# Moving the embedding gathers from behind the first layer norm's power to behind the second one's

### What is the reference?

```python
x = emb[inp]                                   # (64, 128, 256), table of 8000 rows
q, k, v = x @ Wq.T + bq, x @ Wk.T + bk, x @ Wv.T + bv
attn = softmax(q @ k.T / 4)                    # per sequence and head
h = (attn @ v) @ Wo.T + bo
n = layernorm(h)                               # (h - mean) / sqrt(var + 1e-5)
h = h + sigmoid(n @ gate_w.T + gate_b) * scan(n @ B_w.T @ C_w.T, sigmoid(log_decay))
h = h + layernorm(h) @ sign(weight).T
```

### What was edited?

In each turn GpSimd's program takes its parts in another order. Before: the two copies of indices, the first power, the gathers, the second power. After: the first power, the copies of indices, the second power, the gathers. The waits inside the copies move with them.

```diff
             def turn(t, par):
-                copy_ids(t + 2, par)
                 if exists(t - 2):
                     await_event(pool, dve_ve1, 1, t - 2, 1)
                     await_event(pool, dve_xn1, 2, t - 3, 2)
                     nc.gpsimd.tensor_tensor(rs1[:], ve1[:], neg_half[:], ALU.pow).then_inc(rs1_done, 1)
-                gather(t + 2, par)
+                copy_ids(t + 2, par)
                 if exists(t - 3):
                     await_event(pool, dve_ve2, 1, t - 3, 1)
                     await_event(pool, dve_xn2, 2, t - 4, 2)
                     nc.gpsimd.tensor_tensor(rs2[:], ve2[:], neg_half[:], ALU.pow).then_inc(rs2_done, 1)
+                gather(t + 2, par)
                 if isinstance(t, int) and t < 0:
```

### What did one profiled run look like?

How to read it: one execution, slowest core, us unless ns; L and a number is a source line. 1 busy time by engine, 2 the same in 40 slices (tenths; PEclk the granted TensorE clock), 3 DMA queues, 4 the chain that set the end, 5 groups by cost and what they waited for, 6 DMA issues and landing times.

```text
span 819.8 us, 21108 instructions
## 1 busy us (share of the span) xinstructions
PE 730.1 (89%) x7047; PEld 649.4 (79%) x7047; DVE 583.9 (71%) x1307; ACT 582.6 (71%) x1643; POOL 131.0 (16%) x205
## 2 busy tenths in 40 slices
PE   1378999999999999999999999999999999999964
PEld 0367888888898888888888888888888888889754
DVE  5345677877777778777777787777777777777763
ACT  2178887777778777777778777787777777788710
POOL 7110111111110111111101111111011111100110
PEclk9889999999999999999999999999999999999986
DMA  4222223223322331233223312332233123322000
GB/s 130 90 91 78 91 92 104 64 76 96 104 93 93 96 102 57 72 102 102 90 90 102 102 58 73 100 102 90 90 102 102 54 74 102 100 93 85 20 14 26
DMA packets 56015, 69.67 MB, mean 85 GB/s; under 512 B 6768, under 2 KB 41648, under 8 KB 55984
## 3 DMA queue, kind: packets, MB, share of 16 engines
q1 hardware_dynamic: 52048, 60.48, 21.5%
q0 software_dynamic: 3072, 8.39, 4.4%
q10 hardware_dynamic: 864, 0.40, 0.2%
HBM read 10.52 MB, written 8.39 MB: 23 GB/s over the span
## 4 chain that ended last, share of the span: by engine, by line
PE 59%; issue 14%; ACT 9%; DVE 7%; another core or an unknown queue 4%; DMA 2%; SPq 2%; POOL 1%; ACTq 1%; POOLq 0%; DVEq 0%
PE ps_g L624 33%; PE ps_t L696 9%; PE ps_c L624 7%; ACT probs L338 5%; PE ps_s L624 5%; PE ps_g L673 3%; DVE xTl L494 2%; DVE neg_max L486 2%; PE ps_g L722 2%; ACT xTh L364 2%; ACT probsT L347 1%; SPq L234 1%; DMA q_stack<-q_low 1%; DVE raw L452 1%
## 5 line engine op out<-in xcount | busy, mean ns | idle before, releaser
L338 ACT ACTIVATE probs<-ps_s,neg_max 128x128 f32<-128x128 f32 x1024 | 295.4, 386 | 80.1 <-DVE neg_max L486 80.1
L486 DVE TENSOR_REDUCE neg_max<-ps_s 128x4 f32<-128x512 f32 x256 | 176.2, 689 | 139.4 <-PE ps_s L624 136.4
L347 ACT COPY probsT<-ps_t 128x512 f32<-128x512 f32 x256 | 153.1, 598 | 49.9 <-PE ps_t L696 49.2
L696 PE MATMUL ps_t<-ident,probs 128*128 128x128 f32 x1024 | 154.6, 274 | 5.0 <-ACT probsT L347 4.9
L624 PE MATMUL ps_s<-k_stack,q_stack 128*128 128x256 f32 x512 | 124.3, 325 | 7.6 <-DMA q_stack<-q_low 7.5
L696 PEld LDWEIGHTS ps_t<-ident,probs 128*128 128x128 f32 x1024 | 119.6, 141 | 6.8 <-ACT probs L338 3.4
L286 POOL TENSOR_TENSOR rs<-ve,neg_half 128x2 f32<-128x2 f32 x32 | 22.1, 691 | 442.9 <-DVE ve L513 442.9
L624 PEld LDWEIGHTS ps_s<-k_stack,q_stack 128*128 128x128 f32 x512 | 78.1, 193 | 8.5 <-DMA q_stack<-q_low 8.5
L624 PE MATMUL ps_c<-probsT,v_aug 128*32 128x128 f32 x2048 | 83.1, 280 | 0.3 <-ACT probsT L347 0.3
L277 POOL DMA_INDIRECT x_emb<-in_emb,id_col x64 | 65.4, 1022 | 37.5 <-PE ps_g L673 21.7
L357 ACT COPY ctx_raw<-ps_c 128x512 f32<-128x512 f32 x64 | 38.3, 598 | 44.6 <-remote 37.0
(11 more groups left out here) (120 smaller groups left out, 1814.9 us busy)
## 6 DMA issues: line engine op xcount, KB each, us to landing
k_stack<-k_high SPq DMA_DIRECT2D x128, 128.0 KB, 2.4
q_stack<-q_high SPq DMA_DIRECT2D x64, 256.0 KB, 2.5
k_stack<-k_low SPq DMA_DIRECT2D x64, 128.0 KB, 2.4
q_stack<-q_low SPq DMA_DIRECT2D x32, 256.0 KB, 2.5
out<-y SPq DMA_DIRECT2D x32, 256.0 KB, 2.1
x_emb<-in_emb,id_col POOLq DMA_INDIRECT x64, 3.6
raw<-in_wkT SPq DMA_DIRECT2D x1, 256.0 KB, 3.1
raw<-in_wqT SPq DMA_DIRECT2D x1, 256.0 KB, 4.3
```

The costliest lines, as they stand in the source:

```text
L338: last = nc.scalar.activation(probs[s % 2][:, j], ps_s[s % 2][:, j * SEQ:j * SEQ + SEQ], ACT.Exp, bias=neg_max[s % 2][:, j:j + 1])
L347: nc.scalar.copy(probsT[st % 4][:], ps_t[:]).then_inc(act_pT, 1)
L486: nc.vector.tensor_reduce(neg_max[s % 2][:], ps_s[s % 2][:].rearrange("p (h k) -> p h k", h=HPS), axis=AX.X, op=ALU.max, negate=True).then ...
L696: last = nc.tensor.transpose(ps_t[:, j * SEQ:j * SEQ + SEQ], probs[st % 2][:, j], ident[:])
```

### How long did it take before?

| what | value |
|---|---|
| time, median of 3 runs | 822.32 us (821.84 to 824.54) |
| the profiled execution's own time | 821.87 us |
| its span | 819.8 us |
| mean granted TensorE clock | 0.98 |
| PE busy | 730.1 us (89%) |
| DVE busy | 583.9 us (71%) |
| ACT busy | 582.6 us (71%) |
| POOL busy | 131.0 us (16%) |
| DMA, software queue (the gathers) | 3072 packets, 8.39 MB, 4.4% of 16 engines |
| DMA, hardware queue q1 | 52048 packets, 60.48 MB, 21.5% of 16 engines |

### What was predicted before the run?

TensorE, busy for 89% of the span, was taken to bound the kernel. No work was added or removed and any delay of the stacks was expected to stay hidden, giving 822.5 us, between 820.5 and 829.

### Did it help?

Run time went down by 3.8%.

The kernel after takes 792.01 us (median of 10 runs, 788.35 to 793.92) against 823.09 us for the kernel before on the same chip (819.83 to 825.21). The ratio is 0.9616, with a 95% interval of 0.9593 to 0.9639: 3.8% faster. The profiled span fell from 819.8 to 792.8 us, by 27.0 us.

What follows compares the result with a forecast made beforehand.

Steps and rivals of the forecast that it cites:

- TensorE runs with almost no idle time in the middle turns: In middle turns of about 23.6 us, TensorE, busy for 89% of the span, was said to run step after step.
- The powers come no later and the readers of the gathered rows keep their spare time: On GpSimd neither power comes later; gathers end by about 399.9 us, their transposes stand at 410.12: about 10 us spare.
- The gathers' traffic fits into the 1.2 us between the landing of the last stack transfer: On the DMA engines, gathers take 1.2 us per pair, at most filling the spare time; expected half a microsecond or less, hidden.

### Why was the prediction wrong?

The prediction said no change (822.5 us, 820.5 to 829); the kernel became 3.8% faster, 792.0 us.

The main cause: two gathers that GpSimd issues while TensorE's context matmuls end hold back TensorE's events, first of all the one that tells of that end. ScalarE's copy of the context waited for it 1.83 us in a typical turn before the change and 0.27 us after. The cast of the transposed embeddings, which ScalarE runs behind the copy, came 1.55 us later in the turn before the change than after it, and VectorE's subtraction behind the cast too. TensorE's waits for that subtraction were 32.0 us in all before and 4.9 us after: 27.1 us less, where the span fell by 27.0 us. With two gathers whose rows nothing reads put back at the old place the kernel took 829.6 us; with the same bytes in plain loads there, 792.6 us from SyncE and 795.9 us (one run) from GpSimd.

Point by point:

- *TensorE runs with almost no idle time in the middle turns.* Wrong, and the first step to fail. In 542 us of loop turns it idled 28 us, some 1.2 us per turn. In the profile before, its list of waits named the low part of the embeddings 30 times, and the row of ScalarE's context copy had 37.0 us of idle time ahead of it, put down to a remote releaser.
- *The powers come no later and the readers of the gathered rows keep their spare time.* Right: the powers take 0.7 us as before, and TensorE never waits for gathered rows in the loop.
- *The gathers' traffic fits into the 1.2 us between the landing of the last stack transfer (the spread queries and keys of the next pair) and the first matmul that needs it.* Nearly right. The spare time was used up, and TensorE's matmuls wait for that transfer 1.8 us in all between 170 and 700 us, in 3 of some 24 turns. Over the whole run these waits grew by 4.7 us, the small price of the change.

With the gathers alone moved, and the copies of indices left in place, the kernel took 797.0 us (ratio 0.970, 0.967 to 0.974). So the gathers make most of the gain. The rest, 0.9 points of the ratio, is not explained; in that run TensorE waited 3.4 us for the last stack transfer between 170 and 700 us in place of 1.8.

The Trainium skill's "Perfetto Trace Analysis", in its section on the Tensor Engine instruction, says that a matmul's end in the profile is an estimate, and that its event goes out once PSUM has confirmed the writes and is then still to be spread. The trace agrees that the two differ: the context matmuls seemed to end at 409.24 us and the event came at 410.83 us in the kernel before; in the kernel after it was 400.78 and 400.83 us. Whether the confirmation or the spreading was late, no run here shows.

### What carries over to other kernels?

Look at idle time that the profile gives to a releaser it cannot name, and set the start of the producer's last matmul beside the event's time. Here 0.29 to 0.32 us was usual for the matmuls of 128 and 256 columns; 1.87 us was a delayed event, not a slow producer. Price an indirect gather by what else ends while GpSimd issues it, and place it where no other engine sits waiting for TensorE. Where a row transfer needs no indices, a plain load has no such cost here.

### What did the runs show of the hardware?

- At the old place an indirect gather delayed TensorE's events for longer than it ran itself: with one gather of 1.02 us the waiting copy started 1.43 us behind its start, with two 2.15 us behind the first one's. VectorE's event in the same stretch came on time (0.02 us behind v_aug's end), and TensorE kept starting its matmuls on time.
- The number of rows hardly matters: with gathers of 32 rows (0.87 to 0.93 us on GpSimd) the copy waited 1.92 us in the turn shown, with 128 rows (1.00 to 1.02 us) 1.84 us.
- At the new place the same gathers held almost nothing that mattered: in the turn at 386.06 us, TensorE's events recorded 0.46, 0.70 and 1.14 us behind the gather's start were on time, about 0.29 us behind their last matmuls' starts. The next one, of the gate's matmuls, was not: it came 0.57 us behind its last matmul's start, where the kernel before had 0.30 us. How far behind the gather's start an event falls doesn't explain it: with one extra gather at the old place, the event of the context matmuls that was due 0.51 us behind its start was held. Why events pass at the new place and not at the old one stays open; it was not tried.
